# Graph attention on one core: rows of x and of the output moved in halves of four heads, and only the last pair taken bank by bank

## The chip, the cores and the metric

The kernel runs on one core of a Trainium2 chip. The metric is the device time of one execution in microseconds. Before the change it is 2615.71 us, the median of three runs (2615.06, 2615.71 and 2625.84).

The core's engines are TensorE (PE; its weight loads are listed as PEld), VectorE (DVE), ScalarE (ACT), GpSimd (POOL) and SyncE (SP), which only issues DMAs here. They run side by side and meet at semaphores.

## The reference

x has 6144 nodes of 512 features in f32, adj is a 6144 x 6144 matrix of int32 (0 or 1, about 1% ones), and there are 8 heads of 64 features.

```
h   = relu(layernorm(x))
hh  = einsum('ni,hif->hnf', h, W)
s1  = einsum('hnf,hf->hn', hh, a1)
s2  = einsum('hnf,hf->hn', hh, a2)
att = softmax(where(adj > 0, leaky_relu(s1[:, :, None] + s2[:, None, :], 0.2), -9e15))
out = x + elu(concat_heads(einsum('hnm,hmf->hnf', att, hh)))
```

## The kernel before

**The first 400 us.** Three blocks normalise x and compute hh, s1 and s2, turn the first adjacency rows into masks, and write to memory, for each head and each pair of node tiles, the "parts": hh scaled by the two exponentials that the leaky ReLU's two branches need, split into high and low halves in f16. The change does not touch these blocks.

**The main phase.** There are 48 steps, 6 blocks of 1024 output nodes (8 tiles of 128) by 8 heads; step s works on block s // 8 and head s % 8. Within a step, TensorE runs over 24 pairs k of source tiles (256 nodes each). For each pair, ScalarE (line 775), and for some pairs VectorE (line 806), compares s1 with -s2, and VectorE makes two fp8 matrices from the comparison and the transposed adjacency: B of one pair (`make_b`, line 821) and C of two pairs at once (`make_c`, line 827). TensorE multiplies them with the parts (`products`, line 959): 32 products for a pair, into 8 banks of PSUM, one bank for each tile of 128 output nodes. B and C have rings of 4 pairs: `make_b(s, k)` waits until pair k - 4 has been counted in `pair_done`.

**Around the end of a step.** The 24 pairs are not all done in the same order. In the middle, pair by pair and all banks in each. The first two pairs (`FIRST = 2`) and the last two (`LAST = 2`) are done bank by bank, both pairs in a bank before the next bank. So a bank is finished while others still have work (`banks_done`), and can be started again while others are still being read. In front of the first products of a bank stands one product that fills in empty rows (`empty_rows`, line 969), which waits until VectorE has read the bank (`acc_read`). Pairs 22 and 23 are counted in `pair_done` together, when the last bank is through.

**VectorE's order.** It is written out by hand in `step` (line 904): for every two pairs make_b, make_b, perhaps a compare for later, make_c; then, at given k, one piece of the finishing work of the step before (`FINISH`, line 901) and of the mask for a coming block (`MASK_AT`). The finishing work begins at k = 0 with `take_sums`: four `scale_c` (line 846) and four `add_b` (line 853), each for two banks. It goes on with `add_halves`, `invert`, `normalise`, the exponential on ScalarE (line 782), and `elu_below`, `elu`; it ends at k = 22 with `add_residual` (line 893), which adds the attention output into the rows of x that stand in `res`.

**The mask for the block after.** In each of the steps 0 to 38, six chunks of adjacency (512 KB each, line 1011) are loaded by GpSimd's queue into two buffers, and turned by VectorE into a byte mask (line 191). Chunk c may be loaded when the mask of chunk c - 2 is made. When all six are there, SP transposes the mask by DMA (line 195) into the tile that the next block will use, and VectorE must wait for that transpose (`tile_moved`) before it writes the mask anew. SP also loads the parts (line 610, 544 KB for four pairs, three buffers) and s1 (line 604).

**Rows of x and output.** `res` holds 8 tiles of 512 features in f32, the rows of a whole block, for all heads. `load_rows` (line 1018) fills it with four DMAs of 512 KB, `store_rows` (line 1023) writes it out with four. Both stand in GpSimd's unrolled list: the stores of a block at the end of the first step of the next block, after its last adjacency load, and behind a wait for the last residual of the old block, which is added at the end of that step; the loads of the next block one step later behind adjacency load c = 2, and behind a wait for the stores.

Of the kernel before, what the change touches and what calls it, by code (L numbers as in the profile page):

```python
# [5 lines left out]
def gat_kernel(nc, x, adj, w, a1, a2, out):  # L6
# [46 lines left out]
    with ExitStack() as ctx:  # L53
# [3 lines left out]
        def sem(name):  # L57
            return ctx.enter_context(nc.semaphore(name))
# [82 lines left out]
        assert at3 <= SCRATCH  # L141
        res, at4 = carve(scratch, 0, (BT, D), f32, 4)
        c_sums, at4 = carve(scratch, at4, (BT, 2 * FE), f32, 4)
# [30 lines left out]
        def within(value, count):  # L174

            return nc.s_assert_within(value, 0, count - 1, skip_runtime_bounds_check_because=(
                "a shift of a loop's index, whose range is fixed, rounds down"))

        def halved(tile, count):
            if isinstance(tile, int):  # L180
                return tile >> 1
            return within(tile >> 1, count)

        def block_of(step):
# [537 lines left out]
        fill_ready = sem("fill_ready")  # L722
        res_loaded = sem("res_loaded")
        res_done = sem("res_done")
        res_stored = sem("res_stored")
        block = ctx.enter_context(nc.Block())
# [8 lines left out]
        FIRST = 2  # L735
        LAST = 2
        assert FIRST + LAST <= RING
        EXP_AT = 14
        TP = BT // 2

# [56 lines left out]
        def _(dve):  # L797
# [90 lines left out]
            def add_residual(n):  # L888
                last = n - 1
                dve.wait_ge(elu_steps, 2 * n)  # L890
                dve.wait_ge(res_loaded, 16 * (BT // 2) * (block_of(last) + 1))
                cols = res[:, :, bass.ds((last & (H - 1)) * F, F)]
                nc.vector.tensor_tensor(cols, cols, att, ALU.add).then_inc(res_done, 1)
# [6 lines left out]

            FINISH = {0: take_sums, 4: add_halves, 6: invert, 8: normalise, 16: elu_below, 18: elu, 22: add_residual}
            MASK_AT = {8: (0,), 10: (1,), 12: (2,), 14: (3,), 18: (4,), 20: (5,)}

            def step(s, masks, moved, before):
# [3 lines left out]
                for k in range(0, NU, 2):  # L908
                    make_b(s, k)
                    make_b(s, k + 1)  # L910
                    if k + 2 in DVE_CMP:
# [27 lines left out]
            with dve.Fori(MOVED, NS) as s:  # L939
                step(s, False, MOVED, True)  # L940
            for finish in FINISH.values():
                finish(NS)
# [62 lines left out]
        def _(pool):  # L1005
# [7 lines left out]

            def load_rows(b):
                if b > 0:
                    pool.wait_ge(res_stored, 16 * (BT // 2) * b)
                for u in range(BT // 2):
                    pool.dma_start(res[:, 2 * u:2 * u + 2, :], xb_tiles[b, :, u]).then_inc(res_loaded, 16)

            def store_rows(b):  # L1020
                pool.wait_ge(res_done, H * (b + 1))
                for u in range(BT // 2):
                    pool.dma_start(out_tiles[b, :, u], res[:, 2 * u:2 * u + 2, :]).then_inc(res_stored, 16)

            nc.gpsimd.memset(fill_parts, 0.0).then_inc(fill_zero, 1)
            load_rows(0)
            for s in range(NS):
                for c in range(NAC):
                    if s < MASKED:
                        load_adjacency(s, c)  # L1030
                    if c == 2 and s % H == 1 and s > H:
                        load_rows(s // H)
                if s % H == 0 and s > 0:
                    store_rows(s // H - 1)
            store_rows(NB - 1)

            pool.wait_ge(res_stored, 16 * (BT // 2) * NB)

# [22 lines left out]
```

## Time and profile before

| | |
|---|---|
| median of three runs | 2615.71 us |
| the profiled execution, its own time | 2618.5 us |
| its span | 2616.6 us |
| mean granted clock of TensorE | 0.964 |
| busy: VectorE | 2304.6 us (88%) |
| busy: ScalarE | 2228.2 us (85%) |
| busy: GpSimd | 211.4 us (8%) |
| first product of the main phase | 413.8 us |

The profile is of one execution. "Busy" counts the time in which an engine works on an instruction. A row of the timeline gives the start, the length, the engine, the line of the kernel, the operation and how many instructions were merged; in square brackets stands the idle time of the engine before the row and what ended it. Products of TensorE overlap: each is shown 0.22 us long, and they start much closer together. The granted clock is 1.00 when TensorE runs at 2.4 GHz throughout. The steps of the main phase are called by their number s, and the pairs by k; the seam is where one step ends and the next begins.

### The profile page before, as it was taken

How to read it: one execution, taken by the hardware profiler on the slowest of the kernel's cores; microseconds unless marked ns; L12 is line 12 of the kernel's file. 1: busy time of each engine (PE TensorE's matmuls, PEld its weight loads, DVE VectorE, ACT ScalarE, POOL GpSimd, SP SyncE). 2: the span in 40 equal slices, each digit the busy share in tenths (PEclk: the TensorE clock that was granted, in tenths of full speed). 3: DMA queues.
4: the chain of work that ended last, by engine and by line, in shares of the span. 5: the costliest groups of instructions: out<-in, count | busy, mean ns of one | idle time of the engine just before them, and what ended most of it. 6: DMA issues, size and time to landing. Idle time of an engine off the chain costs nothing.

```text
span 2616.6 us, 94232 instructions
## 1 busy us (share of the span) xinstructions
PE 2380.7 (91%) x38226; PEld 2262.4 (86%) x38226; DVE 2304.6 (88%) x3383; ACT 2228.2 (85%) x2221; POOL 211.4 (8%) x345
## 2 busy tenths in 40 slices
PE   7999106999999999998999999999989999999997
PEld 3555006999998999998999999999989999999997
DVE  4434897999998999998999999999989999999987
ACT  3333348999999999999999998999989999999995
POOL 1222001000001000001000001000010000000000
PEclk9999557999999999999999999999999999999998
DMA  5555568666668656669565677666586664333222
GB/s 165 182 180 176 167 238 245 164 183 174 180 181 211 189 165 179 167 179 238 163 192 158 190 177 210 182 172 190 158 215 175 179 183 131 116 122 95 87 87 68
DMA packets 389930, 445.66 MB, mean 170 GB/s; under 512 B 164720, under 2 KB 337136, under 8 KB 389616
## 3 DMA queue, kind: packets, MB, share of 16 engines
q1 hardware_dynamic: 349008, 292.78, 41.4%
q0 software_dynamic: 40608, 147.87, 17.1%
q8 instruction: 297, 4.87, 0.8%
q14 instruction: 17, 0.14, 0.0%
HBM read 363.33 MB, written 39.52 MB: 154 GB/s over the span
## 4 chain that ended last, share of the span: by engine, by line
PE 64%; DVE 10%; issue 6%; DMA 3%; ACT 3%; DVEq 1%; SPq 1%; ACTq 0%; POOL 0%
PE psum L959 64%; ACT arena L775 3%; DVE arena L827 2%; DMA scratch<-parts_dram 2%; DVE arena L806 1%; DVE scratch L638 1%; DVE scratch L853 1%; DVE arena L821 1%; DVE scratch L644 1%; DVE scratch L846 1%; SPq L195 1%; DVE adj_bytes L644 0%; DMA adj_bytes<-in_adj 0%; DMA arena<-s1t_dram 0%; DVEq L806 0%
## 5 line engine op out<-in xcount | busy, mean ns | idle before, releaser
L775 ACT ACTIVATE arena<-arena,neg_s 128x1024 int8 (+1 forms) x1968 | 2053.3, 1138 | 26.9 <-DVE arena L827 14.0
L959 PE MATMUL psum<-arena 128*128 128x130 f16 x24576 | 1441.8, 220 | 37.7 <-DVE arena L827 27.0
L959 PEld LDWEIGHTS psum<-arena 128*128 128x128 fp8e5 x24576 | 1416.8, 98 | 45.7 <-issue 45.5
L821 DVE SCALAR_TENSOR_TENSOR arena<-arena,pattern 128x512 int32<-128x512 int32 x1152 | 823.7, 744 | 105.5 <-PE psum L959 99.6
L959 PE MATMUL psum<-scratch,arena 128*128 128x130 f16 x12288 | 721.9, 221 | 11.7 <-DMA scratch<-parts_dram 11.7
L959 PEld LDWEIGHTS psum<-scratch,arena 128*128 128x128 fp8e5 x12288 | 706.8, 98 | 15.5 <-DMA scratch<-parts_dram 12.2
L827 DVE SCALAR_TENSOR_TENSOR arena<-arena 128x1024 int32<-128x1024 int32 x576 | 701.0, 1217 | 0.0
L806 DVE TENSOR_SCALAR arena<-arena,neg_s 128x1024 uint8 (+1 forms) x336 | 251.7, 749 | 0.0
L1011 POOL DMA_DIRECT2D adj_bytes<-in_adj x234 | 123.6, 528 | 1578.3 <-DVE mask L191 1567.2
L191 DVE TENSOR_SCALAR mask<-adj_bytes 128x1024 uint8<-128x1024 int32 x285 | 194.8, 689 | 20.9 <-DMA adj_bytes<-in_adj 11.5
L969 PE MATMUL psum<-em,tiny 128*128 128x130 bf16 x384 | 85.5, 223 | 136.6 <-DVE arena L827 136.6
L476 PE MATMUL psum<-scratch 128*128 128x512 f32 x384 | 208.3, 634 | 0.0
L969 PEld LDWEIGHTS psum<-em,tiny 128*128 128x128 bf16 x384 | 37.8, 99 | 138.2 <-issue 138.2
L473 PEld LDWEIGHTS psum<-scratch 128*128 128x128 f32 x384 | 70.8, 190 | 82.8 <-issue 81.5
L782 ACT ACTIVATE scratch<-scratch,zero_col 128x512 f32<-128x512 f32 x48 | 34.7, 722 | 97.4 <-DVE scratch L876 97.4
L419 ACT COPY arena<-psum 128x512 f32 (+1 forms) x48 | 27.6, 575 | 95.6 <-PE psum L476 95.6
L846 DVE TENSOR_TENSOR scratch<-psum,coef 128x260 f32<-128x260 f32 x192 | 77.2, 422 | 4.7 <-PE psum L959 2.4
L376 DVE COPY scratch<-psum 128x32 f32 (+1 forms) x24 | 4.6, 191 | 84.7 <-PE psum L473 84.7
L853 DVE TENSOR_TENSOR scratch<-scratch,psum 128x260 f32<-128x260 f32 x192 | 75.7, 415 | 0.0
L314 POOL TENSOR_TENSOR scratch<-scratch,arena 128x512 f32<-128x512 f32 x48 | 56.9, 1186 | 196.9 <-ACT arena L419 196.9
L679 ACT CAST scratch<-scratch 128x1040 f16<-128x1040 f32 x32 | 34.4, 1075 | 40.8 <-DVE scratch L638 39.5
L458 PEld LDWEIGHTS psum<-ident,scratch 128*128 128x128 f32 x192 | 21.6, 144 | 43.0 <-ACT scratch L407 22.9
(81 smaller groups left out, 644.5 us busy)
## 6 DMA issues: line engine op xcount, KB each, us to landing
adj_bytes<-in_adj POOLq DMA_DIRECT2D x234, 512.0 KB, 4.5
arena<-parts_dram SPq DMA_DIRECT2D x192, 544.0 KB, 3.9
scratch<-parts_dram SPq DMA_DIRECT2D x96, 544.0 KB, 4.9
adj_bytes<-in_adj SPq DMA_DIRECT2D x51, 512.0 KB, 4.4
arena<-s1t_dram SPq DMA_DIRECT2D x48, 512.0 KB, 5.2
parts_dram<-scratch SPq DMA_DIRECT2D x16, 1088.0 KB, 4.6
scratch<-in_x SPq DMA_DIRECT2D x24, 512.0 KB, 5.5
scratch<-in_x POOLq DMA_DIRECT2D x24, 512.0 KB, 6.9
```

The costliest lines, as they stand in the source:

```text
L191: return nc.vector.tensor_scalar(mask[:, bass.ts(chunk, AC)], rows, 0.0, float(TOP), ALU.is_gt, ALU.mult)
L473: last_s = nc.tensor.matmul(bank[4][:, e * 2 * H:(e + 1) * 2 * H], hn_t[:, k % 2, c, e, :], v_sb[:, c, :], start=(c == 0), stop=(c == KC - ...
L476: last = nc.tensor.matmul(bank[2 + e][:, :], hn_t[:, k % 2, c, e, :], w_sb[:, c, :], start=(c == 0), stop=(c == KC - 1))
L775: nc.scalar.activation(cmps[:, k % CRING, :, e], s1b[:, bass.ds(s & 1, 1), :].rearrange("p a n -> p (a n)"), ACT.Sign, bias=neg_s2[:, 2 * ...
L806: nc.vector.tensor_scalar(cmp8[:, k % CRING, :, 1], s1b[:, bass.ds(s & 1, 1), :].rearrange("p a n -> p (a n)"), neg_s2[:, 2 * k + 1:2 * k ...
L821: nc.vector.scalar_tensor_tensor(out=b32[:, k % RING, :], in0=cmp32[:, k % CRING, :], scalar=pattern32[:, bass.ds(k * H + (s & (H - 1)), 1 ...
L827: nc.vector.scalar_tensor_tensor(out=c32[:, k % RING:k % RING + 2, :].rearrange("p a n -> p (a n)"), in0=cmp32[:, k % CRING:k % CRING + 2, ...
L846: nc.vector.tensor_tensor(c_sums[:, 2 * i:2 * i + 2, :], halves(i, 1), coef[:, bass.ds(last & (H - 1), 1), bass.ds(BT * block_of(last) + 2 ...
L853: nc.vector.tensor_tensor(c_sums[:, 2 * i:2 * i + 2, :], c_sums[:, 2 * i:2 * i + 2, :], halves(i, 0), ALU.add).then_inc(acc_read, 1)
L959: last = nc.tensor.matmul(bank[t][:, which * HALF:(which + 1) * HALF], of[:, k % RING, t * P:(t + 1) * P, e], parts_ring[k // CH % SLOTS][ ...
L969: nc.tensor.matmul(bank[t][:, HALF:2 * HALF].rearrange("p (l f) -> p l f", l=2), tiny[:], fill_parts[:, s & (H - 1), None, :].broadcast_to ...
L1011: pool.dma_start(adj_in[:, c % 2], adj_tiles[tile // 2, tile % 2, :, c * AC:(c + 1) * AC]).then_inc(adj_ready[c % 2], 16)
```

## The change

`res` is kept as two slots of 8 tiles by 256 features, each for four heads of a block; with 6 blocks there are 12 halves, and half j uses slot j % 2. Each slot has its own semaphores. Loads and stores move 256 KB each, in rows of 1 KB. At the start the halves 0 and 1 are loaded. Later the four stores of half h - 1 are issued at step 4h + 1, one behind each adjacency load c = 2 to 5, and the four loads of half h + 1 in the same way at step 4h + 2. `add_residual` waits for both slots' load counts, by values computed from the step. `LAST` becomes 1, so that pair 22 is done in the order of the middle pairs and counted by itself, and only pair 23 goes bank by bank. `take_sums` moves from behind make_c(0) to between make_b(2) and make_b(3).

```diff
-        res, at4 = carve(scratch, 0, (BT, D), f32, 4)
+        res, at4 = carve(scratch, 0, (2, BT, D // 2), f32, 4)
...
+        def half_of(step):
+            if isinstance(step, int):
+                return step >> (H.bit_length() - 2)
+            return within(step >> (H.bit_length() - 2), 2 * NB)
+
+        def rows_needed(step, slot):
+
+            if isinstance(step, int):
+                return (step // (H // 2) + 2 - slot) // 2
+            return within((step + (2 - slot) * (H // 2)) >> (H.bit_length() - 1), NB + 1)
...
-        LAST = 2
+        LAST = 1
         assert FIRST + LAST <= RING
         EXP_AT = 14
+        SUMS_AT = 2
...
             def add_residual(n):
                 last = n - 1
                 dve.wait_ge(elu_steps, 2 * n)
-                dve.wait_ge(res_loaded, 16 * (BT // 2) * (block_of(last) + 1))
-                cols = res[:, :, bass.ds((last & (H - 1)) * F, F)]
+                for k in range(2):
+                    dve.wait_ge(res_loaded[k], 16 * (BT // 2) * rows_needed(last, k))
+                cols = res[:, bass.ds(half_of(last) & 1, 1), :, bass.ds((last & (H // 2 - 1)) * F, F)].rearrange(
+                    "p a t f -> p (a t) f")
                 nc.vector.tensor_tensor(cols, cols, att, ALU.add).then_inc(res_done, 1)
...
-            FINISH = {0: take_sums, 4: add_halves, 6: invert, 8: normalise, 16: elu_below, 18: elu, 22: add_residual}
+            FINISH = {4: add_halves, 6: invert, 8: normalise, 16: elu_below, 18: elu, 22: add_residual}
...
                 for k in range(0, NU, 2):
                     make_b(s, k)
+                    if before and k == SUMS_AT:
+                        take_sums(s)
                     make_b(s, k + 1)
...
+            take_sums(NS)
             for finish in FINISH.values():
                 finish(NS)
...
-            def load_rows(b):
-                if b > 0:
-                    pool.wait_ge(res_stored, 16 * (BT // 2) * b)
-                for u in range(BT // 2):
-                    pool.dma_start(res[:, 2 * u:2 * u + 2, :], xb_tiles[b, :, u]).then_inc(res_loaded, 16)
-
-            def store_rows(b):
-                pool.wait_ge(res_done, H * (b + 1))
-                for u in range(BT // 2):
-                    pool.dma_start(out_tiles[b, :, u], res[:, 2 * u:2 * u + 2, :]).then_inc(res_stored, 16)
+            def rows_of(tensor, half, u):
+                return tensor[half // 2, :, u, :, (half & 1) * (D // 2):(half & 1) * (D // 2) + D // 2]
+
+            def load_rows(half, us):
+                if half >= 2 and us[0] == 0:
+                    pool.wait_ge(res_stored[half & 1], 16 * (BT // 2) * (half // 2))
+                for u in us:
+                    pool.dma_start(res[:, half & 1, 2 * u:2 * u + 2, :], rows_of(xb_tiles, half, u)).then_inc(
+                        res_loaded[half & 1], 16)
+
+            def store_rows(half, us):
+                pool.wait_ge(res_done, H // 2 * (half + 1))
+                for u in us:
+                    pool.dma_start(rows_of(out_tiles, half, u), res[:, half & 1, 2 * u:2 * u + 2, :]).then_inc(
+                        res_stored[half & 1], 16)
 
             nc.gpsimd.memset(fill_parts, 0.0).then_inc(fill_zero, 1)
-            load_rows(0)
+            for half in range(2):
+                load_rows(half, range(BT // 2))
             for s in range(NS):
+                half, at = s // (H // 2), s % (H // 2)
                 for c in range(NAC):
                     if s < MASKED:
                         load_adjacency(s, c)
-                    if c == 2 and s % H == 1 and s > H:
-                        load_rows(s // H)
-                if s % H == 0 and s > 0:
-                    store_rows(s // H - 1)
-            store_rows(NB - 1)
+                    if half > 0 and at == 1 and c >= 2:
+                        store_rows(half - 1, [c - 2])
+                    if half > 0 and at == 2 and c >= 2 and half + 1 < 2 * NB:
+                        load_rows(half + 1, [c - 2])
+            store_rows(2 * NB - 1, range(BT // 2))
```

## Rows read from the trace of the kernel before

**Rows 1.** The page's part 1: busy us (share of the span) x instructions
```profile
PE 2380.7 (91%) x38226; PEld 2262.4 (86%) x38226; DVE 2304.6 (88%) x3383; ACT 2228.2 (85%) x2221; POOL 211.4 (8%) x345
```

**Rows 2.** TensorE's timeline, pair 2 of four steps: start, length, engine, line, what
```profile
464.91 5.26 PE L959 MATMUL psum<-arena 128*128 128x130 f16 x90 [0.49 <-DVE arena L827]
...
1331.86 1.35 PE L959 MATMUL psum<-arena 128*128 128x130 f16 x21 [0.49 <-DVE arena L827]
...
1376.61 0.61 PE L959 MATMUL psum<-arena 128*128 128x130 f16 x8 [0.50 <-DVE arena L827]
...
2559.07 3.11 PE L959 MATMUL psum<-arena 128*128 128x130 f16 x52 [0.49 <-DVE arena L827]
```

**Rows 3.** TensorE's timeline in the steps after s = 16 and s = 32
```profile
1206.62 9.34 PE L959 MATMUL psum<-scratch,arena 128*128 128x130 f16 x128 [5.04 <-DMA scratch<-parts_dram]
...
1927.84 10.84 PE L959 MATMUL psum<-arena 128*128 128x130 f16 x163 [4.88 <-issue]
...
1957.26 9.04 PE L959 MATMUL psum<-arena 128*128 128x130 f16 x128 [3.97 <-DVE arena L827]
```

**Rows 4.** Windows: stretch, length, busy of each engine, granted clock, DMA share, GB/s
```profile
822.00:867.00 45.00, 38.75 (x632) 38.31 (x630) 35.95 (x49) 39.11 (x38) 5.50 (x10) 0.92 0.87 248
```

**Rows 5.** GpSimd's timeline at the end of step 16
```profile
1180.81 2.11 POOL L1023 DMA_DIRECT2D out<-scratch  x4 [11.84 <-DVE scratch L893]
```

**Rows 6.** DMA issues, 1170 to 1215 us: count, KB each, median us to landing
```profile
scratch<-parts_dram SPq DMA_DIRECT2D x1, 544.0 KB, 16.5
...
arena<-mask SPq DMA_TRANSPOSE x1, 24.0
```

**Rows 7.** DMA issues, 1285 to 1330 us, an ordinary step
```profile
adj_bytes<-in_adj POOLq DMA_DIRECT2D x6, 512.0 KB, 4.9
...
arena<-mask SPq DMA_TRANSPOSE x1, 9.3
```

**Rows 8.** Timeline of VectorE and TensorE at an ordinary seam, 1368 to 1377 us
```profile
1368.65 0.75 DVE L821 SCALAR_TENSOR_TENSOR arena<-arena,pattern 128x512 int32<-128x512 int32 x1 [0.34 <-PE psum L959]
...
1370.45 0.76 DVE L846 TENSOR_TENSOR scratch<-psum,coef 128x260 f32<-128x260 f32 x2
1371.12 0.41 DVE L853 TENSOR_TENSOR scratch<-scratch,psum 128x260 f32<-128x260 f32 x1
...
1371.80 0.41 DVE L853 TENSOR_TENSOR scratch<-scratch,psum 128x260 f32<-128x260 f32 x1
1371.86 0.22 PE L969 MATMUL psum<-em,tiny 128*128 128x130 bf16 x1
...
1372.24 0.43 DVE L846 TENSOR_TENSOR scratch<-psum,coef 128x260 f32<-128x260 f32 x1
...
1373.25 1.41 DVE L821 SCALAR_TENSOR_TENSOR arena<-arena,pattern 128x512 int32<-128x512 int32 x2
...
1375.24 1.22 DVE L827 SCALAR_TENSOR_TENSOR arena<-arena 128x1024 int32<-128x1024 int32 x1
1375.49 0.61 PE L959 MATMUL psum<-arena 128*128 128x130 f16 x8
```

**Rows 9.** Timeline, chunk c = 2: VectorE waiting (step 1285 to 1330), load and mask (next)
```profile
1304.92 0.69 DVE L191 TENSOR_SCALAR mask<-adj_bytes 128x1024 uint8<-128x1024 int32 x1 [0.35 <-DMA adj_bytes<-in_adj]
...
1343.50 0.53 POOL L1011 DMA_DIRECT2D adj_bytes<-in_adj  x1 [22.49 <-DVE mask L191]
...
1349.31 0.69 DVE L191 TENSOR_SCALAR mask<-adj_bytes 128x1024 uint8<-128x1024 int32 x1
```

**Rows 10.** Line 1023 in the last 27 us: its four stores, and their landing
```profile
L1023 POOL DMA_DIRECT2D out<-scratch x4: 531/534/536, 2604.9 to 2606.5; - x4
...
DMA to landing us min/median/max: 3.0/4.2/5.4
```

**Rows 11.** The page's part 3: queue, packets, MB, share of 16 engines
```profile
q1 hardware_dynamic: 349008, 292.78, 41.4%
q0 software_dynamic: 40608, 147.87, 17.1%
```

More of the change, by code:

```diff
@@ L722, in gat_kernel @@
         fill_ready = sem("fill_ready")
-        res_loaded = sem("res_loaded")
+        res_loaded = [sem(f"res_loaded{k}") for k in range(2)]
         res_done = sem("res_done")
-        res_stored = sem("res_stored")
+        res_stored = [sem(f"res_stored{k}") for k in range(2)]
         block = ctx.enter_context(nc.Block())
@@ L1030, in _ @@
                         load_adjacency(s, c)
-                    if c == 2 and s % H == 1 and s > H:
-                        load_rows(s // H)
-                if s % H == 0 and s > 0:
-                    store_rows(s // H - 1)
-            store_rows(NB - 1)
-            pool.wait_ge(res_stored, 16 * (BT // 2) * NB)
+                    if half > 0 and at == 1 and c >= 2:
[3 more added lines that the diff above has]
+            store_rows(2 * NB - 1, range(BT // 2))
+            for half in range(2):
+                pool.wait_ge(res_stored[half], 16 * (BT // 2) * NB)
 _INS = ["x", "adj", "L0_gnn_W", "L0_gnn_a1", "L0_gnn_a2"]
```

## The prediction

> **What bounds the kernel now.** I read the busy shares first, then TensorE's own timeline from step to step, then the two places where it is interrupted, then the DMA views of those places. TensorE is busy 91% of the span [rows 1]. What matters is how the rest is lost. In the main phase every step of 24 pairs of node tiles starts its third pair 44.74 or 44.75 us after the one before, and always after an idle of 0.49 to 0.50 us that VectorE's L827 (the C weights of pairs 2 and 3) ends [rows 2]. A step has 776 products (8 of L969, 768 of L959). The eight restart groups of 9 products begin every 0.51 us (first product of the first group 1371.86; the eight of the last group from 1375.49, one product after its start) [rows 8], so a product takes 0.0568 us and 776 take 44.07 us. The loss of a step is thus 44.74 - 44.07 = 0.67 us: the idle that is shown, and the depth of the pipeline (a product is shown 0.22 us long but starts every 0.057). TensorE's own rate sets the step, with 0.67 us of it lost to a chain on VectorE.
>
> From pair 2 of step 1 (464.91) to pair 2 of step 47 (2559.07) lie 46 steps in 2094.16 us [rows 2]. At 44.74 us each they would take 2058.0. The other 36.1 us are lost at four places only, in the steps after s = 8, 16, 24 and 32. The idle there is 5.75, 5.95, 5.82 and 8.85 us, 26.4 in all (most of the second and all of the fourth are shown in [rows 3]: 5.04, and 4.88 + 3.97). The rest of the 36.1 is pipeline depth (8 gaps by 0.16) and the slower clock behind them: the granted clock of the stretch 822 to 867 us is 0.92 where ordinary stretches show 1.00, because a part of it runs at the lower level after a pause [rows 4]; 128 products take 9.34 us there instead of 7.42 [rows 3].
>
> What the four places have in common: at the end of these steps GpSimd issues four stores of 512 KB of output in 2.1 us, and the next two adjacency loads directly behind them, within the same half microsecond in which SP starts the transpose of the mask [rows 5]. That transpose then lands after 24.0 us instead of 9.3, and the next chunk of parts after 16.5 us [rows 6, 7]. TensorE stands until the parts are there, and VectorE until the mask buffer is free. A fifth store, after s = 40, costs nothing: no adjacency and no transposes are left then. The four loads of x come a step later, behind load c = 2.
>
> **The change, part by part.** *Rows in halves.* Stores of a half go out in the next step but one after its last head's sums were taken (s = 4h+1), one piece of 256 KB behind each of the adjacency loads c = 2 to 5; the loads of the half after next go the same way at s = 4h+2. Both waits of GpSimd are met long before: the last residual of the half is added behind the last pairs of step 4h, a third of a step earlier, and the stores precede the loads into that slot by a step. So nothing is queued behind a wait. The transpose is issued at the seam of two steps and lands in 9.3 us. The burst stood right beside it; the pieces start behind c = 2, which is issued at 1343.50 in a step whose pair 2 began at 1331.86 [rows 2, 9], some 16 us after the seam. I price the removal at the whole excess, -36 us. What is late next is the 0.67 us of each step again.
>
> Against it stands what the pieces do at their new place. There are 18 steps with adjacency loads that now carry 1 MB more. Only c = 2 and c = 3 are tight: issued 1343.50, used by VectorE at 1349.31, so 5.8 us are allowed; the median landing is 4.9, and once in an ordinary step VectorE already waited 0.35 us at 1304.92, without a loss on TensorE, since VectorE otherwise idles 0.34 us at the step's seam [rows 7, 8, 9]. A piece is issued behind its load and is an eighth of a store that showed 5.4 us from issue to landing for the last of four 512 KB ones [rows 10]: 0.7 us of the engines' time, between loads 3.7 us apart. Floor: nothing. Ceiling: each of the 18 steps late by 1 us, 18 us. I take 2, since the row nearest to it (0.35 us) cost nothing. The pieces' runs are 1 KB instead of 4. The hardware queue, at 0.84 KB a packet, shows 41.4% x 16 x 2616.6 / 349008 = 50 ns; the software queue, at 3.6 KB, 176 ns [rows 11]. Per KB that is 59 against 48 ns, nothing at this volume. The 48 more issues of 0.53 us [rows 10] are 25 us of GpSimd, which is busy 8% of the span. At the start eight issues stand before the first adjacency load instead of four (2 us); VectorE asks for it behind pair 8, eight pairs of 1.8 us later. The residual add is the same 128x512 instruction, with a second wait and more register work ahead of it: 0 to 0.2 us a step, inside the 0.34 us of idle [rows 8].
>
> *Last pair alone bank by bank, and the sums one instruction later.* The chain that costs 0.67 us begins where VectorE sees pair 21 done (1368.65) and runs through make_b(1), make_c(0), four scale_c and four add_b (1370.45 to 1373.25), make_b(2), make_b(3), a compare and make_c(2), whose start is 1375.24 and whose length is 1.22; TensorE goes on 0.15 us later [rows 8, 2]. With T = 1371.86, the first product of the new step, pair 21 is seen at T-3.21, that is 0.48 after its last product started (65 x 0.0568 before T). Now pair 22 is released alone, 1.82 us after pair 21: seen at T-1.39. VectorE reaches make_b(2) at T-1.41, so it waits next to nothing there, and takes 0.66. The sums then run from T-0.73; banks 0 and 1 are complete since T-0.95 (24 products before the end, plus 0.48). The first add_b, which stood at 1371.12 and was through at T-0.33, is now through at T+0.34 to T+0.36: **TensorE waits about 0.5 us at the first bank**, where it never waited. But its wait for make_c(2) shrinks by as much: VectorE's work between T-3.21 and the end of make_c(2) is the same list in another order, less about 0.1 us that it stood for bank 7 in the midst of the sums (the second add_b starts at 1371.80, the third scale follows 0.44 later where 0.34 is usual). New: TensorE's restart begins at T+0.51, ends at T+4.59, and goes on at T+4.68 instead of T+4.75. The loss is 0.60 instead of 0.67. Over 47 steps that is -3 us if the 0.1 was a wait, 0 if it was not; I take -2.
>
> *The end.* The banks of the last step come within 1.8 us instead of 3.7, so the sums start later and end 0.5 us later. The last store is 4 x 256 instead of 4 x 512 KB: the issues take the same 1.6 us, but the last piece lands like a first one, 3.0 us after issue, not 5.4 [rows 10]: -2.4. Together -2.
>
> Sum: -36 + 2 - 2 - 2 = -38 us. The profiled execution took 2618.5 us (span 2616.6 and 1.9 around it), 2.8 above the median shown of 2615.7; so 2580.5 for such an execution, and **2578** against the median.
>
> The Trainium skill (DMA: Bandwidth & Descriptors, "Anatomy of one DMA — SWDGE (gpsimd) path") speaks against halving the pieces: a fixed cost of about 2.0 us for each DMA whatever its size, and so 48 more of them would be up to 96 us by the page. The landing of 3.0 us for a first 512 KB store [rows 10] agrees with a large fixed part. But no engine waits for these DMAs one by one, so the sum above goes without it.
>
> **The rivals.** *The collision comes back in small coins.* Each piece shares the 16 engines with the adjacency load that follows it. For: at 1304.92 a load already came late, and loads just behind a burst of rows took over 20 us. Against: those stood behind 2 MB and a transpose, and a piece is an eighth of that, with 3.2 us before the next load is issued. At the ceiling, 1 us in each of 18 steps: 2594. It decides if c = 3 lands over 5.8 us after issue. The same page says (Queues, rings and completion order) that a completion count lands only after every earlier write of that DMA engine, in all its queues. This is how a load could wait for a store's writes to memory; the 24 us of the transpose behind the stores would fit, and no row here proves it.
>
> *Slower: make_b(2) waits at the head of VectorE's queue.* It stands before the sums now, and needs pair 22. If its release is seen only with pair 23's (T+0.44 instead of T-1.39), the sums, make_b(3), the compare and make_c(2) all move back: TensorE goes on at T+6.5, 1.76 us worse a step, 47 steps: +83, less 38: 2660. It decides once the release comes more than 0.8 us later than I have it (38/47). Against: pair 22 becomes a pair like 21, which is released singly now and seen 0.48 us after its last product starts.
>
> *The stalls stay.* If not the burst of rows but the transpose with two adjacency loads were to blame, moving rows would save little: 2612. Against: the same transpose and loads are there in every step up to 39, and land in 9.3 and 4.9 us [rows 7].
>
> *The step's loss shrinks more.* If TensorE's pair 22 in the ordinary order lets the whole chain slide forward and only 0.2 us of loss is left, 47 x 0.45 = 21 us more: 2557. Against: make_b(1) still waits for pair 21, and the list behind it is as long.
>
> **How the numbers follow.** Forecast 0.72; small coins 0.14; slower 0.05; stalls stay 0.05; more than forecast 0.04. Within 0.5% (13 us, what a measurement can tell) is above 2602.6 and below 2628.8. Faster: 0.72 + 0.13 + 0.04 = 0.89; same: 0.05 and the bad tail of the small coins, 0.06; slower 0.05. The range takes in the floor and most of the ceiling of the small coins and, below, a step gain of twice what I took: 2568 to 2600.
>
> **What would show it.** In the profile after: no idle of TensorE over 1 us behind s = 8, 16, 24, 32, and a granted clock of 1.00 there; transposes that land in about 9 us at all seams; stores of 256 KB landing in 3 to 6 us; in each step about 0.5 us of idle before the first L969, ended by an add_b, and 0.1 or none before pair 2; steps of 44.67 us; VectorE's make_b(2) before the first scale_c with no idle over 0.1 us. Mask conversions that wait for adjacency in steps 4h+1 and 4h+2 would speak for the small coins. An idle before make_b(2) that ends with the last product would make the prediction wrong.

## The result, and the profile after

| | before | after |
|---|---|---|
| median | 2616.9 us (4 runs) | 2580.8 us (4 runs, 2578.8 to 2584.6) |
| ratio to before, 95% interval | | 0.9857 [0.9831, 0.9882] |
| profiled span | 2616.6 us | 2578.6 us |

The change makes the kernel 36 us faster. The forecast was 2578 in a range of 2568 to 2600.

First TensorE at the places where it used to stand. The timeline of TensorE after, at the seam that answers to the second interruption of [rows 3], and the window that answers to [rows 4] (columns as there):

```profile
1180.13 0.22 PE L986 MATMUL psum<-em,tiny 128*128 128x130 bf16 x1 [0.35 <-DVE scratch L865]
...
1224.95 0.22 PE L986 MATMUL psum<-em,tiny 128*128 128x130 bf16 x1 [0.35 <-DVE scratch L865]
```

```profile
822.00:867.00 45.00, 44.64 (x782) 44.22 (x781) 43.98 (x65) 43.68 (x44) 6.12 (x10) 1.00 0.70 201
```

From step 1 on no idle is left but the one at the first bank of each step, 0.35 us (0.20 to 0.26 in the last nine). The stretch in which the clock was 0.92 is at 1.00. GpSimd's timeline in a step 4h+1 shows the pieces, each behind an adjacency load:

```profile
658.60 0.53 POOL L1028 DMA_DIRECT2D adj_bytes<-in_adj  x1 [22.85 <-DVE mask L202]
659.13 0.75 POOL L1044 DMA_DIRECT2D out<-scratch  x1
662.42 0.55 POOL L1028 DMA_DIRECT2D adj_bytes<-in_adj  x1 [2.54 <-DVE mask L202]
662.96 0.73 POOL L1044 DMA_DIRECT2D out<-scratch  x1
```

Now an ordinary seam, against [rows 8]: the timeline of VectorE and TensorE after.

```profile
1355.54 0.75 DVE L833 SCALAR_TENSOR_TENSOR arena<-arena,pattern 128x512 int32<-128x512 int32 x1 [0.34 <-PE psum L976]
1356.21 1.22 DVE L839 SCALAR_TENSOR_TENSOR arena<-arena 128x1024 int32<-128x1024 int32 x1
1357.35 0.75 DVE L833 SCALAR_TENSOR_TENSOR arena<-arena,pattern 128x512 int32<-128x512 int32 x1
1358.02 0.76 DVE L858 TENSOR_TENSOR scratch<-psum,coef 128x260 f32<-128x260 f32 x2
1358.69 0.42 DVE L865 TENSOR_TENSOR scratch<-scratch,psum 128x260 f32<-128x260 f32 x1
1359.26 0.22 PE L986 MATMUL psum<-em,tiny 128*128 128x130 bf16 x1 [0.35 <-DVE scratch L865]
...
1362.02 1.23 DVE L839 SCALAR_TENSOR_TENSOR arena<-arena 128x1024 int32<-128x1024 int32 x1
...
1363.77 1.42 DVE L833 SCALAR_TENSOR_TENSOR arena<-arena,pattern 128x512 int32<-128x512 int32 x2 [0.52 <-ACT arena L787]
```

make_b(1), make_c(0), make_b(2), two scales, an add; TensorE starts 0.15 us after that add ends, 0.51 us after it could (0.35 of idle, and 0.16 because a product is shown 0.22 us long but starts every 0.057). make_c(2) ends at 1363.25, and pair 2 follows with no idle that the timeline lists. New is the last row: VectorE stands 0.52 us before make_b(4). It is put down to ScalarE, but it needs pairs 0 and 1, which TensorE releases together at the end of the restart: the eighth group starts at 1362.83, its last product 0.45 later, and 0.49 after that make_b(4) begins. That is the 0.48 us of delay known from pair 21.

And the start of the main phase, which I had not looked at again: the DMA issues of 404 to 412 us after, and TensorE and VectorE at 431 to 433 us.

```profile
scratch<-in_x POOLq DMA_DIRECT2D x8, 256.0 KB, 9.3
adj_bytes<-in_adj POOLq DMA_DIRECT2D x2, 512.0 KB, 16.8
...
arena<-mask SPq DMA_TRANSPOSE x1, 25.2
```

```profile
431.26 0.69 DVE L202 TENSOR_SCALAR mask<-adj_bytes 128x1024 uint8<-128x1024 int32 x1 [2.94 <-DMA arena<-mask]
...
432.53 3.70 PE L976 MATMUL psum<-scratch,arena 128*128 128x130 f16 x40 [3.25 <-DMA scratch<-parts_dram]
```

The same picture as the four interruptions of before, at a new place: a late transpose (17.5 us before, 25.2 now), late parts, TensorE idle for 3.25 us. The late parts were also issued late. SP issues them behind the transpose, and issuing the transpose held it for 19.56 us:

```profile
405.94 19.56 SPq L206 DMA_TRANSPOSE arena<-mask  x1
425.56 0.57 SPq L621 DMA_DIRECT2D scratch<-parts_dram  x1
```

Where the span of 38.0 us went, cut at TensorE's marks in both profiles: up to the first product -1.7 (413.8 to 412.1, in blocks that the change does not touch); step 0, +5.2 (46.36 to 51.58 us up to step 1's first product), 0.5 of it the wait at the first bank; the 46 steps from step 1 to step 47, -36.9 (2094.15 to 2057.24); step 47 -0.6; the end, from the last product's start, -4.0 (17.7 to 13.7). Within the 46 steps the four interrupted ones give back 36.6 (they took 52.34 to 56.99 us where 44.74 is usual). What is left nets to nearly nothing: the steps with masks take 44.78 us on average instead of 44.74, the last eight 44.45 instead of 44.64.

### The profile page after: what moved, and what is told of

It is laid out like the page before. It is cut to its first block, busy times and chain, and to the rows that moved or that the text cites. A ratio compares the mean times of both kernels' runs of the same rounds, so it can differ in the third digit from the quotient of the medians.

```text
span 2578.6 us, 94511 instructions
## 1 busy us (share of the span) xinstructions
PE 2378.1 (92%) x38226; PEld 2255.3 (87%) x38226; DVE 2306.8 (89%) x3383; ACT 2230.1 (86%) x2221; POOL 254.9 (10%) x393
## 4 chain that ended last, share of the span: by engine, by line
PE 82%; DVE 4%; issue 2%; DMA 1%; ACT 0%; DVEq 0%; POOL 0%; SPq 0%
PE psum L976 81%; DVE scratch L649 1%; PE psum L986 1%; DVE scratch L655 1%; DVE scratch L865 1%; DVE adj_bytes L655 0%; DMA arena<-s1t_dram 0%; DMA scratch<-parts_dram 0%; ACT arena L787 0%; POOL out L1044 0%; DVE arena L839 0%; DVE scratch L858 0%; DVEq L858 0%; DVE arena L833 0%; DVEq L628 0%
## 5 line engine op out<-in xcount | busy, mean ns | idle before, releaser
L1044 POOL DMA_DIRECT2D out<-scratch x48 | 34.6, 757 | 412.2 <-DVE scratch L907 409.2
```

## The experiments

Twelve kernels ran. The ratios stand beside the kernel before, on the same chip each time.

**The order alone.** The rows as before; the edit to the kernel before:

```diff
-        LAST = 2
+        LAST = 1
...
-            FINISH = {0: take_sums, 4: add_halves, ...
+            FINISH = {4: add_halves, ...
...
                     make_b(s, k)
+                    if before and k == SUMS_AT:
+                        take_sums(s)
                     make_b(s, k + 1)
```

> The kernel before with the order change alone: LAST = 1 and the sums between make_b(2) and make_b(3); the rows of x and output still move in 512 KB pieces, the stores in one burst at the seam. Theory (the burst at the seam costs the 36 us, the order next to nothing): the four interruptions of TensorE at steps 9, 17, 25 and 33 are back with 5 to 9 us of idle each, steps with masks take 44.75 us, the last eight 44.45 instead of 44.64, and the time is 2614 to 2617. Rival (the order of the last pair brought part of the gain): 2605 or less.

Measured: 2615.8 us, ratio 0.9998 [0.9982, 1.0014]. TensorE's timeline in the profile (the third and fourth interruption also have a second idle of 2.4 and 2.7 us):

```profile
830.36 4.24 PE L963 MATMUL psum<-arena 128*128 128x130 f16 x72 [2.35 <-issue]
838.71 9.06 PE L963 MATMUL psum<-scratch,arena 128*128 128x130 f16 x128 [4.11 <-DMA scratch<-parts_dram]
...
1560.64 12.92 PE L963 MATMUL psum<-arena 128*128 128x130 f16 x175 [6.60 <-issue]
```

The order of the last pair and of the sums gives nothing by itself.

**The rows alone.**

```diff
-        LAST = 1
+        LAST = 2
...
-            FINISH = {4: add_halves, ...
+            FINISH = {0: take_sums, 4: add_halves, ...
...
-                    if before and k == SUMS_AT:
-                        take_sums(s)
```

> The changed kernel with LAST = 2 and the sums again behind make_c(0): only the move of the rows is left. Theory: 2582 (2580.8 and 1.5 for the last eight steps, less 0.4 at the end), TensorE idles 0.49 before pair 2 of each step and never before the first bank, no interruption at steps 9 to 33. Rival (the order brought part): 2590 or more.

Measured: 2584.4 us (2578.9 to 2587.3), 0.9871 [0.9845, 0.9898]. No interruption at steps 9 to 33; the idle of 0.49 before pair 2 is back. So the rows carry the gain. The 2 us above the expectation can be put down to step 0, where TensorE idled 5.68 us in this profile.

**The start.** Halves 0 and 1 of x behind adjacency loads of steps 0 and 1.

```diff
-            for half in range(2):
-                load_rows(half, range(BT // 2))
...
+                    if s < 2 and c >= 2:
+                        load_rows(s, [c - 2])
```

> The changed kernel, but the rows of x for halves 0 and 1 are not loaded in one burst of eight at the start: each piece goes behind adjacency loads c = 2 to 5 of steps 0 and 1. Theory (the burst at the start delays the first transpose and the parts, and cost step 0 about 5 us that I had put at nothing): no idle of 3.25 us at 432 us, the transpose of step 0 lands in about 10 us instead of 25, time 2575 to 2577. Rival (the 3.25 us come from the parts' own first loads): 2580 to 2582, the idle stays.

Measured: 2576.7 us (2575.2 to 2577.6), 0.9846 [0.9826, 0.9867]. The transpose of step 0:

```profile
arena<-mask SPq DMA_TRANSPOSE x1, 10.5
```

The idle is gone, and with it most of the spread between executions. The eight loads at the start cost 4 us. This kernel is the base of the following ones where they say so; it is called the late start.

**The compares behind make_c.**

```diff
-                    if k + 2 in DVE_CMP:
+                    if k + 2 in DVE_CMP and k > 4:
                         compare(s, k + 2)
                     make_c(s, k)
+                    if k + 2 in DVE_CMP and k <= 4:
+                        compare(s, k + 2)
```

> The changed kernel, but VectorE's compares for pairs 4 and 6 stand behind make_c(2) and make_c(4) instead of before them. Theory (in the steps with masks about 0.15 us are lost unseen, because make_c(2) is a hair late for pair 2, and make_b(4), which now waits 0.52 us for pairs 0 and 1, makes C late for pair 4): the idle of 0.35 before the first bank stays, steps with masks take 44.60 to 44.65 instead of 44.76, time about 2575. Rival (products in these steps simply run slower): steps stay at 44.76, time 2581. Second rival (a compare right before the make_b that needs it opens a gap on VectorE): slower than 2583.

Measured: 2581.4 us (2575.6 to 2585.1), 0.9862 [0.9838, 0.9885]. By the time the first rival, by the trace the theory. TensorE's timeline, the start and two seams:

```profile
429.11 5.71 PE L978 MATMUL psum<-arena 128*128 128x130 f16 x69 [2.88 <-issue]
439.61 9.55 PE L978 MATMUL psum<-scratch,arena 128*128 128x130 f16 x128 [4.79 <-DMA scratch<-parts_dram]
...
1363.68 0.22 PE L988 MATMUL psum<-em,tiny 128*128 128x130 bf16 x1 [0.35 <-DVE scratch L865]
1408.34 0.22 PE L988 MATMUL psum<-em,tiny 128*128 128x130 bf16 x1 [0.35 <-DVE scratch L865]
```

Steps with masks take 44.60 us instead of 44.76 (44.63 to 44.68 instead of 44.79 to 44.90 where rows move), but step 0, still with its eight loads, idled 7.67 us instead of 3.25. The gain of some 6 us in the steps hid behind a start that varies from execution to execution, and the measured time shows none of it; its transpose landed after 31.0 us here.

**Stores in a burst at the seam** (on the late start). All four of a half at the end of step 4h, behind the wait for its residual:

```diff
-                    if half > 0 and at == 1 and c >= 2:
-                        store_rows(half - 1, [c - 2])
...
+                if half > 0 and at == 0:
+                    store_rows(half - 1, range(BT // 2))
```

> Built on the changed kernel with the late start loads (2576.7 measured). The four stores of 256 KB of a half are issued in one burst at the seam of two steps, where the kernel before had its stores of 512 KB. Theory (the place beside the transpose is what costs): at the 9 seams that still have masks the transpose lands after 12 us or more instead of 9; half the bytes of the old burst, so less than half of its 9 us a time: 1 to 4 us each, 2586 to 2612. Rival (what helped is that a burst is only 1 MB): 2576 to 2580, no interruptions.

Measured: 2608.3 us, 0.9969 [0.9954, 0.9984], 32 more than the late start. GpSimd's timeline at one seam, and the DMA issues there (1535 to 1550 us):

```profile
1540.97 2.82 POOL L1044 DMA_DIRECT2D out<-scratch  x4 [13.40 <-DVE scratch L907]
1543.27 1.62 POOL L1028 DMA_DIRECT2D adj_bytes<-in_adj  x2
```

```profile
out<-scratch POOLq DMA_DIRECT2D x4, 256.0 KB, 16.6
adj_bytes<-in_adj POOLq DMA_DIRECT2D x2, 512.0 KB, 19.9
...
arena<-mask SPq DMA_TRANSPOSE x1, 22.8
```

In the profile TensorE was interrupted at six seams, for up to 5.8 us. Halves and pieces of 256 KB save nothing if they stand at the seam.

**A burst away from the seam** (on the late start).

```diff
-                    if half > 0 and at == 1 and c >= 2:
-                        store_rows(half - 1, [c - 2])
-                    if half > 0 and at == 2 and c >= 2 and half + 1 < 2 * NB:
-                        load_rows(half + 1, [c - 2])
+                    if half > 0 and at == 1 and c == 2:
+                        store_rows(half - 1, range(BT // 2))
+                    if half > 0 and at == 2 and c == 2 and half + 1 < 2 * NB:
+                        load_rows(half + 1, range(BT // 2))
```

> Built on the changed kernel with the late start loads (2576.7 measured). The four pieces of a half, stores at steps 4h+1 and loads at 4h+2, are issued in one burst behind adjacency load c = 2 instead of one behind each of c = 2 to 5. Theory (place): at most 5 us more, 2577 to 2582, VectorE's wait for load c = 3 short or absent. Rival (spreading is what helps, a burst hurts wherever it is): load c = 3 lands 2 to 3 us late in 18 steps, TensorE loses 1 to 3 us each, 2595 or more.

Measured: 2581.9 us, 0.9875 [0.9856, 0.9893]: 5 us more. The waits of TensorE for C weights are 0.2 to 1.6 us at six places. So of the way from the seam burst to the spread pieces, the place is worth 26 us and the spreading 5 (the loads stand in a burst here too, which they did not at the seam).

**Pair 22 released with pair 23** (on the late start), the sums still behind make_b(2).

```diff
-        LAST = 1
+        LAST = 2
```

> Built on the changed kernel with the late start loads (2576.7 measured). LAST = 2 again, but the sums stay behind make_b(2): pair 22 is now released only with pair 23. This is the slower rival of the prediction made real. Theory: VectorE stands before make_b(2) until 0.44 us after TensorE's last product, TensorE goes on with pair 2 1.76 us later a step than in the changed kernel: 47 x 1.76 = 83, 2660. Rival (the chain has slack that the trace does not show): under 2620.

Measured: 2720.1 us, 1.0402 [1.0382, 1.0423], 143 more than the late start instead of 83. VectorE's and TensorE's timeline, and two windows behind a restart:

```profile
1320.92 0.75 DVE L833 SCALAR_TENSOR_TENSOR arena<-arena,pattern 128x512 int32<-128x512 int32 x1 [1.74 <-PE psum L976]
...
1322.82 0.22 PE L986 MATMUL psum<-em,tiny 128*128 128x130 bf16 x1 [2.17 <-DVE scratch L865]
...
1369.43 0.22 PE L986 MATMUL psum<-em,tiny 128*128 128x130 bf16 x1 [2.17 <-DVE scratch L865]
...
1417.64 0.22 PE L986 MATMUL psum<-em,tiny 128*128 128x130 bf16 x1 [2.17 <-DVE scratch L865]
```

```profile
1322.80:1330.00 7.20, 7.18 (x126) 7.16 (x127) 6.69 (x12) 7.20 (x8) 0.00 (x0) 1.00 0.38 99
1369.40:1376.00 6.60, 6.57 (x88) 6.60 (x89) 4.46 (x9) 6.60 (x8) 0.00 (x0) 0.74 0.42 114
```

The mechanism is as forecast: make_b(2) waits at the head of VectorE's queue. A step takes 46.6 us where the clock holds, 1.8 more than 44.76, as worked out (1.76). But about three steps in four take 48.2 (and all of the last eight 47.9): behind the idle of 2.17 us, with TensorE busy up to it, the granted clock is 0.74 over the next 6.6 us, which means that about half of it ran at 1.2 GHz. 6.6 x 0.26 = 1.7 us, in 36 steps: the missing 60.

**Everything together.** Late start, compares behind make_c, and the sums reordered so that the first add follows the first scale:

```diff
                 scale_c(0)
-                for i in range(1, TP):
+                add_b(0)
+                scale_c(1)
+                for i in range(2, TP):
                     scale_c(i)
                     add_b(i - 1)
```

> Three changes on top of the changed kernel: rows of x for halves 0 and 1 loaded behind adjacency loads of steps 0 and 1, the compares for pairs 4 and 6 behind make_c(2) and make_c(4), and the sums in the order scale 0, add 0, scale 1, scale 2, add 1 and so on, so that the first banks are free 0.2 to 0.3 us sooner. Theory: -5 for the start, -6 for the compares (both seen one by one), and 0.2 x 47 = -10 for the first bank: 2560 to 2565, idle before the first bank 0.1 to 0.15 instead of 0.35. Rival (an add right behind the scale it needs opens a gap of 0.3 us on VectorE, which gives the gain back): 2570 to 2573.

Measured: 2561.5 us (2560.5 to 2562.3), 0.9799 [0.9783, 0.9814]: the fastest of all, 19 us under the changed kernel. TensorE's timeline lists no idle from the first product of the main phase to the last (very short ones it does not list); two seams:

```profile
1348.85 0.22 PE L990 MATMUL psum<-em,tiny 128*128 128x130 bf16 x1
...
1393.31 0.22 PE L990 MATMUL psum<-em,tiny 128*128 128x130 bf16 x1
```

Steps with masks take 44.41 us, 44.44 to 44.50 where rows move too; the last eight take 44.20.

**The sums' order alone** (on the late start): of the kernel just told, only the diff shown there.

> The changed kernel with the late start loads (2576.7 measured) and only the order of the sums changed: scale 0, add 0, scale 1, and so on; the compares stand as in the changed kernel. Theory (the first bank and make_c(2) are two limits of nearly the same length; freeing the first bank alone moves the loss to make_c(2), which comes 0.1 us later still): 2574 to 2579, idle before the first bank gone, an idle of about 0.5 us before pair 2 back. Rival (the first bank is the only limit): 47 x 0.25 = 12 us less, 2565.

Measured: 2578.1 us, 0.9855 [0.9835, 0.9875]. TensorE's timeline:

```profile
1360.86 11.04 PE L978 MATMUL psum<-arena 128*128 128x130 f16 x192 [0.23 <-DVE arena L839]
```

The loss moved from the first bank to pair 2, as expected: alone it gives nothing, together with the compares it gives 9 us more than they do (15.2 under the late start, of which the compares are worth 6 by the step times; the two without the new order of the sums did not run together). The idle before pair 2 is 0.23 instead of the 0.5 named, since part of the wait stayed at the first bank, too short to be listed.

**What at the seam does the harm.** Three kernels on the late start. First, the four loads of a half (1 MB read) right ahead of the transpose, behind adjacency loads c = 0 and 1; the stores stay spread.

```diff
-                    if half > 0 and at == 2 and c >= 2 and half + 1 < 2 * NB:
-                        load_rows(half + 1, [c - 2])
+                    if half > 0 and at == 2 and c == 1 and half + 1 < 2 * NB:
+                        load_rows(half + 1, range(BT // 2))
```

> The changed kernel with the late start loads (2576.7 measured), but the four loads of a half of x (reads of memory, 1 MB) are issued in one burst right before the transpose of the mask at the seam into step 4h+2; the stores stay spread. Theory (any megabyte that shares the engines with the transpose delays it): like the burst of stores at the seam, 20 to 35 us more, 2597 to 2612. Rival (only stores do it, since completions wait for the receipts of their writes): 2577 to 2581.

Measured: 2578.3 us, 0.9858 [0.9838, 0.9878]. Transposes at these seams land after 11 to 15 us, and TensorE was interrupted once, for 1.48 us. The DMA issues at that seam (1390 to 1400 us):

```profile
scratch<-in_x POOLq DMA_DIRECT2D x4, 256.0 KB, 7.3
adj_bytes<-in_adj POOLq DMA_DIRECT2D x1, 512.0 KB, 5.3
arena<-mask SPq DMA_TRANSPOSE x1, 15.0
```

My theory fell. The rival, that only stores do it, was tested by putting the loads where the stores had stood, behind a wait and ahead of the adjacency loads:

```diff
-                    if half > 0 and at == 2 and c >= 2 and half + 1 < 2 * NB:
-                        load_rows(half + 1, [c - 2])
+                if half > 0 and at == 1 and half + 1 < 2 * NB:
+                    pool.wait_ge(res_done, H // 2 * half + 1)
+                    load_rows(half + 1, range(BT // 2))
```

> The changed kernel with the late start loads (2576.7 measured). The four loads of a half of x are issued in one burst at the seam after step 4h+1, behind a wait for that step's residual, so that they stand just where the four stores stood in the run with the burst of stores at the seam: half a microsecond behind the transpose, with the next two adjacency loads queued behind them. The earlier run with loads at the seam had the adjacency loads ahead of the burst. Theory (only stores hurt): transposes land within 15 us, no or one or two short interruptions, 2577 to 2582. Rival (the place in the queue ahead of two adjacency loads makes the harm, whatever the direction): 2595 to 2610, like the stores.

Measured: 2606.2 us, 0.9966 [0.9948, 0.9983]. The DMA issues at one such seam (1205 to 1225 us; three of the four pieces fall in it):

```profile
scratch<-in_x POOLq DMA_DIRECT2D x3, 256.0 KB, 16.1
...
arena<-mask SPq DMA_TRANSPOSE x1, 21.7
```

Reads there hurt as much as stores: direction is not the cause. Between the two kernels with loads, the difference is the place in GpSimd's queue. GpSimd waits for the residual before it issues the burst, and the two adjacency loads, which in an ordinary step go out 6 and 3 us before the transpose, are queued behind that wait and that burst. So 2 MB instead of 1 are issued within 4 us behind the transpose. One more thing differs: here the whole burst goes out 0.5 to 3.6 us behind the transpose; in the kernel with the loads ahead, two or three of its four pieces went out before the transpose. No run separates the two. Last, the seam burst of stores with its transpose replaced by a plain DMA of the same 768 KB (those mask tiles are not transposed):

```diff
-                        transpose_mask(nc.sync, slice(half * NU, (half + 1) * NU), ...
+                        if s > 1 and s % 4 == 1:
+                            nc.sync.dma_start(adj_t[:, half * NU:(half + 1) * NU, ...].bitcast(bf16),
+                                mask_units.rearrange("p (u c) -> p u c", u=NU)).then_inc(tile_moved, 16)
+                        else:
+                            transpose_mask(nc.sync, slice(half * NU, (half + 1) * NU), ...
```

> The kernel with the burst of four stores at the seam (2608.3 measured), in which the transpose of the mask beside each burst is a plain copy of the same 768 KB into the same place: those mask tiles are not transposed. Theory (the burst hurts because it meets a transpose): no interruptions, 2577 to 2583. Rival (the burst with parts, s1 and adjacency loads is enough): 2595 or more.

Measured: 2577.3 us, 0.9851 [0.9831, 0.9871]; one interruption of 0.6 us. The DMA issues at 1530 to 1550 us, against those of the seam burst above:

```profile
out<-scratch POOLq DMA_DIRECT2D x4, 256.0 KB, 7.0
adj_bytes<-in_adj POOLq DMA_DIRECT2D x2, 512.0 KB, 10.5
arena<-mask SPq DMA_DIRECT2D x1, 768.0 KB, 13.7
```

The same bytes at the same place cost next to nothing without the transpose. It takes both: a transpose, and about 2 MB of other traffic queued beside it. Part of the plain copy's gain may come by SP: issuing the copy held it for 0.65 us, issuing the transpose for 8.14 at the seam above, and the next parts are issued behind it. That alone does little harm. In the kernel with the loads ahead, SP was held for 8.0 to 11.7 us at these seams, and the parts issued then landed in 4.8 to 5.3 us; in the one with the loads behind, it was held for 4.9 to 9.3 us and the parts took 12.7 to 17.8. Whether a 1 MB burst of stores with the adjacency loads ahead of it would be harmless too, as the loads were, was not tried.

**What TensorE waits for.** Late parts are only one half of it. Many of the longer idles of TensorE in the kernels above are put down to "issue", which means that the profile shows nothing that it waited for. But the trace has a DMA queue q8, "instruction", which in the main phase brings 16 KB about every 7.2 us, the time of 128 products; I take it for TensorE's own instructions. The DMA queues of the seam burst of stores, 1536 to 1553 us and 1553 to 1555 us (packets, MB, share of 16 engines):

```profile
q1 hardware_dynamic: 3004, 1.68, 68.6%
q0 software_dynamic: 121, 0.43, 24.7%
...
q8 instruction: 1, 0.02, 5.6%
```

For 18 us no instructions came (packets at 1535.00 and 1553.04, the second done at 1554.85), and TensorE stood for 5.78 us and went on at 1556.44. It is the same everywhere: in the profiles of before and of the experiments, 23 idles of TensorE in the main phase, of 0.47 us and more, are put down to "issue". Every one ends 1.3 to 1.6 us after such a packet has landed, and all but one of these packets (the first of the main phase, in the kernel with the compares moved) came 11 to 18 us behind the one before. Of the 26.4 us of idle in the kernel before, 10.7 are of this kind, 11.7 are late parts, and 4.0 are put down to VectorE.

## Why the prediction was right, point by point

**Removal of the interruptions, -36.** Measured -36.6 in the profile. Right in size, and the place carries it (26 of the 32 us between seam burst and late start) more than the size of the pieces, as the prediction argued. Not seen: GpSimd's own wait at the seam has a part in the harm, since it held two adjacency loads back until they fell beside the transpose; how large a part is open. The prediction named the loads behind the stores, but took them for victims only. Half seen: "TensorE stands until the parts are there" covers 11.7 of the 26.4 us of idle; 10.7 us are late instructions by the reading above, which the prediction's own row (4.88, "issue") shows and the text passes over.

**The pieces at their new place, +2.** Steps 4h+1 take 44.81 to 44.90 us and steps 4h+2 44.79, against 44.75 to 44.77 of the others: about 0.06 and 0.03, 0.8 us over 18 steps. VectorE waited for adjacency three times from 600 to 2500 us, 0.6 us in all. Right; the small coins did not come. The issues were mispriced without harm: a piece takes 0.72 to 0.75 us to issue, not 0.53, and GpSimd is busy 43.5 us more (254.9 against 211.4), not 25.

**The eight issues at the start, nothing.** Wrong: +4.7 in the profile, 4 us by the late start. The prediction gave "2 us" of issue time with cover and stopped there. It never asked what the burst meets, though it had just explained that a burst beside a transpose was the whole trouble, and SP starts one there too. The bytes are not new: the kernel before loads the same 2 MB there in four pieces, its transpose lands after 17.5 us, and TensorE does not stand. With eight pieces the first adjacency load goes out 3.6 us later than with four (6.2 against 2.6 us behind the first piece) and lands later. Whether the smaller pieces or this delay do it was not separated.

**The order of the last pair and the sums, -2.** The wait at the first bank (0.5 forecast, 0.51 measured) and the times of make_b(2) and the first add are right to a few hundredths. The net is nothing (ratio 0.9998 alone), because the chain has a third limit that the prediction missed: make_b(4), behind pairs 0 and 1. With the first bank late, their release comes late, and C for pair 4 with it; about 0.1 us a step, too short to show as idle on TensorE (its first product of pair 4 starts 0.17 us behind the one before, where 0.057 is usual). Moving the compares took it away (44.60 a step).

**The end, -2.** -4.0. The sums end 0.4 later as forecast (0.5), and what follows gave 4.4 instead of 2.4. The landing of the last four is 3.0/4.2/5.4 in [rows 10] and this after:

```profile
DMA to landing us min/median/max: 2.5/3.1/3.4
```

From the first issue to the last landing 7.0 us became 5.1: that is the 2 us I counted. The other 2.5 lie between the last landing and the end of the span (4.7 us, now 2.1), which I had taken as fixed; what the program does there the trace does not show.

**The sum.** -38 forecast; -38.0 in the profiled spans, -36 in the medians. That it fits more closely than its terms is luck: the start (+5) was missed and the order's -2 did not come, and -1.7 before the main phase, which the change does not touch, -0.6 in step 47 and -2 more at the end than forecast made up for most of it.

**The rivals.** The stalls did not stay. The slower rival's mechanism is real, and its price was too low: 143 us, not 83, since it left out the clock. The page's rule that a completion count lands only after every earlier write of its DMA engine (the Trainium skill, DMA: Bandwidth & Descriptors, Queues, rings and completion order) was offered as a reason for the 24 us. No run here decides on the rule. Loads did the same harm as stores, but a load writes too, into the core's memory. With the plain copy the same stores stood ahead of the same loads, and all landed within 13.7 us at the seam shown, so stores ahead of loads are not enough for the 24 us.

## What to carry to other kernels

A wait on a DMA queue is paid by what stands behind it: look where the next loads land when the wait ends, and keep that away from a DMA transpose. Where TensorE's idle is put down to "issue", look when its instruction packets came. Look at every place where a burst can meet the transpose, the start too. Where TensorE waits for a hand-over of several steps, list all its releases (here three within 0.1 us of each other) before moving one: of two reorderings one gave 6 us alone by the step times and the other nothing, and both together 15.

## What the runs showed of the hardware

A DMA transpose of 768 KB that lands in 7 to 10 us in an ordinary step took 12 to 23 us with 2 MB of ordinary traffic queued beside it (20 to 24 with 3 MB, before), and that traffic took 10 us longer than beside a plain copy of the same size (19.9 against 10.5 us for the adjacency loads). Direction made no difference. Issuing the transpose holds SP for about 5 to 7 us in an ordinary step, up to 11.7 beside a burst and 19.56 at the start of the main phase; the plain copy held it for 0.65.

The instruction queue's packets of 16 KB (every 7.2 us in the main phase) came up to 18 us apart at these seams, and TensorE stood for up to 5.8 us there (7.15 us in the kernel with the order alone), until 1.3 to 1.6 us after the late packet had landed.

An idle of TensorE of 0.35 us in every step left the granted clock at 1.00. One of 2.17 us a step was followed in about three steps of four by a stretch of 6.6 us at 0.74, which cost 1.6 to 1.7 us more.
